# Neighbour scores with four heads as weight columns, a moved transpose, and the scaling of the keys moved off VectorE, in a four-block kernel

**Profiler page.** How to read it: one execution, slowest core, us unless ns; L and a number is a source line. 1 busy time by engine, 2 the same in 40 slices (tenths; PEclk the granted TensorE clock), 3 DMA queues, 4 the chain that set the end, 5 groups by cost and what they waited for, 6 DMA issues and landing times. The chain is left out here.

```text
span 2678.3 us, 48960 instructions
## 1 busy us (share of the span) xinstructions
PE 2291.2 (86%) x18264; PEld 1230.5 (46%) x18264; DVE 1927.2 (72%) x2616; ACT 1678.4 (63%) x3473; POOL 1485.7 (55%) x866
## 2 busy tenths in 40 slices
PE   3676477886986899999999999999999946987697
PEld 1454236753773333333333333333333323874486
DVE  6655796579555687788777787778878469558755
ACT  3554156754872477777777677777777734874595
POOL 3000261046011498989998998899999956015402
PEclk9777688998896799999999999999999968998898
DMA  2100001100200000000000000000000010200111
GB/s 77 42 4 2 27 0 44 36 14 1 57 24 22 1 1 1 1 1 1 1 1 1 1 1 1 1 1 1 1 1 1 1 27 1 61 19 14 22 44 31
DMA packets 37698, 39.12 MB, mean 15 GB/s; under 512 B 14724, under 2 KB 26136, under 8 KB 37464
## 3 DMA queue, kind: packets, MB, share of 16 engines
q1 hardware_dynamic: 37464, 35.98, 5.5%
HBM read 15.52 MB, written 1.05 MB: 6 GB/s over the span
## 5 line engine op out<-in xcount | busy, mean ns | idle before, releaser
L1519 POOL TENSOR_TENSOR bh_acc<-bh_acc,bh_pt 128x1024 f32<-128x1024 f32 x448 | 1058.4, 2363 | 107.3 <-ACT bh_pt L1754 51.5
L1656 DVE TENSOR_REDUCE bh_mx<-bh_psM 128x2 f32<-128x1024 f32 x512 | 622.1, 1215 | 251.9 <-PE bh_psM L1552 251.9
L1754 ACT ACTIVATE bh_pt<-bh_psS 128x1024 f32<-128x1024 f32 x512 | 496.7, 1022 | 275.9 <-PE bh_psS L1567 275.1
L1579 PE MATMUL bh_psO<-bh_pt,bh_v 128*64 128x512 f32 x2048 | 495.8, 605 | 0.0
L1567 PE MATMUL bh_psS<-bh_qT,bh_kT 64*128 64x512 f32 x2048 | 484.2, 592 | 1.4 <-ACT bh_psS L1742 1.4
L1742 ACT COPY bh_psS<-bh_row 128x1024 f32<-128x1024 f32 x321 | 325.0, 1031 | 0.0
L1552 PE MATMUL bh_psM<-bh_kr,bh_qr 64*128 64x512 f32 x1024 | 269.4, 520 | 19.1 <-DVE bh_mx L1656 15.1
L1567 PEld LDWEIGHTS bh_psS<-bh_qT,bh_kT 64*128 64x128 f32 x2048 | 193.8, 186 | 142.3 <-issue 95.8
L1689 DVE COPY bh_psS<-bh_row 128x1024 f32<-128x1024 f32 x191 | 232.7, 1218 | 30.1 <-ACT bh_pt L1754 30.0
L1552 PEld LDWEIGHTS bh_psM<-bh_kr,bh_qr 64*128 64x128 f32 x1024 | 105.5, 187 | 306.3 <-issue 301.8
L1579 PEld LDWEIGHTS bh_psO<-bh_pt,bh_v 128*64 128x64 f32 x2048 | 124.4, 136 | 221.1 <-issue 202.8
(11 more groups left out here) (463 smaller groups left out, 4520.3 us busy)
## 6 DMA issues: line engine op xcount, KB each, us to landing
f_wqkv<-in_wqkv SPq DMA_DIRECT2D x6, 768.0 KB, 4.2
f00b_vs<-f_V SPq DMA_DIRECT2D x32, 128.0 KB, 2.3
f01b_vs<-f_V SPq DMA_DIRECT2D x32, 128.0 KB, 2.3
f10b_vs<-f_V SPq DMA_DIRECT2D x32, 128.0 KB, 2.3
f11b_vs<-f_V SPq DMA_DIRECT2D x32, 128.0 KB, 2.3
g_tab<-in_tables SPq DMA_DIRECT2D x1, 2048.0 KB, 10.0
f_w<-in_w SPq DMA_DIRECT2D x4, 341.0 KB
a_v<-a_v SPq DMA_DIRECT2D x8, 144.0 KB, 2.8
```

The source lines that it names most:

```text
L1519: pool.tensor_tensor(acc[:, j % 2], acc[:, j % 2], pt[:, n % RING], ALU.add).then_inc(k.summed, 1)
L1579: last = pe.matmul(psO[half[h], :], v[:, kt, gr * B_HD:(gr + 1) * B_HD], pt[:, n % RING, h, :], start=kt == 0, stop=kt == KEYS - 1)
L1656: dve.tensor_reduce(mx[:, j % 2, q, :, c], psM[:], axis=AX.X, op=ALU.max).then_inc(k.topped, 1)
L1754: act.activation(pt[:, n % RING], psS[:, 2 * (n % 2):2 * (n % 2) + 2, :], ACT.Exp).then_inc(k.exped, 1)
```

**Starting point.**

| quantity | value |
|---|---|
| median of 3 runs | 2679.17 us (2678.75 to 2681.18) |
| the profiled execution: its own time | 2680.15 us |
| the profiled execution: span on the core | 2678.3 us |
| mean granted TensorE clock | 0.918 of full speed |
| TensorE busy | 2291.2 us, 86% |
| VectorE busy | 1927.2 us, 72% |
| ScalarE busy | 1678.4 us, 63% |
| GpSimd busy | 1485.7 us, 55% |

**Reference program.**

```python
# attention a: 16 heads of 8, every query sees its 32 neighbours on either side
s = einsum('bhsd,bhsd->bhs', qh, k_shifted_by_w) / sqrt(8)     # for w in 0..64
s = s + rel_bias[off + 64]; s = where(inside_the_sequence, s, -inf)
attn = softmax(scores over w); out = sum_w attn[w] * v_shifted_by_w
# (gated with a linear attention, projected, added to x)

# feed-forward block, per layer (two layers, and the block is called twice: four passes)
q, k, v = split(shift_token(x) @ wqkv)                         # 8 heads of 64
q = l2norm(q) * q_scale; k = l2norm(k) * k_scale
q, k = rotary_xpos(q, k)
x = x + local_attention(q * 8, k, v) @ wo                      # windows of 64
x = x + mlp(shift_token(x))
```

**Modification.** It touches two stages. In the neighbour attention the scores of a tile become 16 products: the masked queries of four heads by 32 positions are 128 weight columns, multiplied with the 96 keys of their block, so a partition now stands for (head within its four, query) and a slot of 96 for the block. The bias table is stored once per head in that order and repeated over the blocks in the add; the two mask additions at the ends of the sequence become additions on the 32 outside keys only. The step that turns an output tile (`turn_out`) goes from the end of TensorE's round to the beginning of the next.

In the projection of the feed-forward pass `scale_k` leaves VectorE: heads 0 to 3 are scaled by ScalarE, in four activations, and heads 4 to 7 by GpSimd, in one product. The rotated tiles have three buffers in place of two, and TensorE turns a tile one step later.

```diff
...
 A_HEADS, A_HD = 16, 8
+A_BLOCK = 32
+A_SPAN = A_BLOCK + 2 * HALO_A
+BLOCKS_A = BANK // A_BLOCK
 F_HEADS, F_HD, F_INNER, F_DEPTH = 8, 64, 512, 2
...
                 for i in range(4):
-                    last = act.activation(g.qm[:, i, c * BANK:(c + 1) * BANK], psQ[:, 0, :], ACT.Identity,
+                    last = act.activation(g.qm[:, c * BLOCKS_A:(c + 1) * BLOCKS_A, i, :],
+                                          psQ[:, 0, :].rearrange("p (k r) -> p k r", r=A_BLOCK), ACT.Identity,
                                           bias=shift[:, i:i + 1], scale=gain[:, i:i + 1])
...
                 wait(pe, k.added, 2 * t)
-                for i in range(4):
-                    for b in range(4):
-                        at = t * P + b * W
-                        for q in range(4):
-                            last = pe.matmul(psS[part(b), q, i * N:(i + 1) * N], g.qm[part(q), i, at:at + W],
-                                             g.klocT[part(q), at:at + N], start=True, stop=True)
+                for b in range(4):
+                    at = t * P + b * W
+                    for q in range(4):
+                        last = pe.matmul(psS[:, q, b * N:(b + 1) * N], g.qm[part(q), 4 * t + b].rearrange("p i r -> p (i r)"),
+                                         g.klocT[part(q), at:at + N], start=True, stop=True)
                 last.then_inc(k.scored, 1)
...
                     for b in range(4):
-                        last = pe.matmul(out3[part(b), h, :], pts[0:N, t % 2, h, part(b)], g.v4[0:N, b, t, h, :],
+                        last = pe.matmul(out3[part(b), h, :], pts[0:N, t % 2, h // 4 * 4 + b, part(h % 4)], g.v4[0:N, b, t, h, :],
                                          start=True, stop=True)
...
             for i in range(NT + 3):
+                if 3 <= i:
+                    turn_out(i - 3)
                 if 1 <= i <= NT:
...
                     weigh(i - 1)
-                if 3 <= i:
-                    turn_out(i - 3)
...
                 wait(dve, k.exped, 4 * (t - 2) + 2 * half + 2)
-                ins = dve.tensor_tensor(biased[:, t % 2, cut].rearrange("p (q i) n -> p q (i n)", q=2),
-                                        psS[:, 2 * half:2 * half + 2, 0:4 * N],
-                                        g.relb[:, cut].rearrange("p (q i) n -> p q (i n)", q=2), ALU.add)
-                ins.then_inc(k.added, 1)
+                four = biased[:, t % 2, cut].rearrange("p (q b) n -> p q b n", q=2)
+                dve.tensor_tensor(four, psS[:, 2 * half:2 * half + 2, 0:4 * N].rearrange("p q (b n) -> p q b n", b=4),
+                                  bc(g.relb[:, 2 * half:2 * half + 2], 2, 4), ALU.add).then_inc(k.added, 1)
                 if t in (0, NT - 1):
                     dve.wait_ge(k.added, 2 * t + half + 1)
-                    dve.tensor_tensor(biased[:, t % 2, cut], biased[:, t % 2, cut], bc(g.edge[:, min(t, 1), :], 1, 8), ALU.add)\
-                       .then_inc(k.edged, 1)
+                    outside = four[:, :, 0, 0:HALO_A] if t == 0 else four[:, :, 3, N - HALO_A:N]
+                    dve.tensor_scalar(outside, outside, NEG, None, ALU.add).then_inc(k.edged, 1)
...
         g.v4 = m.sb("v4", [P, 4, NT, A_HEADS, A_HD + 1])
-        g.qm = m.sb("qm", [P, 4, S])
+        g.qm = m.sb("qm", [P, S // A_BLOCK, 4, A_BLOCK])
         g.klocT = m.sb("klocT", [P, S + 2 * HALO_A])
...
         g.KS = m.sb("KS", [P, P])
-        g.relb = m.sb("relb", [P, A_HEADS, A_SPAN])
-        g.edge = m.sb("edge", [P, 2, A_SPAN])
+        g.relb = m.sb("relb", [P, 4, A_SPAN])
         g.hmask = m.sb("hmask", [P, 4])
...
         part_s = m.sb("part_s", [P, 2 * F_INNER])
-        rot = m.sb("rot", [P, 2, 2 * F_INNER])
+        rot = m.sb("rot", [P, 3, 2 * F_INNER])
         kn = m.sb("kn", [P, 2, F_INNER])
...
         H2 = F_HD // 2
+        LOW = F_HEADS // 2
+        CUT = LOW * F_HD
...
-            pipeline(pool, NT, [(norms, 3), (tables, 1)], tail=NT)
+            def scale_high(t, s):
+                wait(pool, k.rn_done, t + 1, base)
+                wait(pool, k.rot_done, t + 1, base)
+                wait(pool, k.turned, t - 1, base)
+                pool.tensor_tensor(kn[:, s, CUT:].rearrange("p (h d) -> p h d", d=F_HD),
+                                   rot[:, t % 3, F_INNER + CUT:].rearrange("p (h d) -> p h d", d=F_HD),
+                                   bc(g.rn[:, t, F_HEADS + LOW:], 2, F_HD), ALU.mult).then_inc(k.k_high, 1)
+
+            pipeline(pool, NT, [(norms, 3), (scale_high, 3), (tables, 1)], tail=NT)
...
                 for j in range(4):
-                    pe.transpose(psR[:, 0, j * P:(j + 1) * P], rot[:, s, j * P:(j + 1) * P], g.ident[:])
-                pe.wait_ge(k.k_scaled, t + 1 + base)
+                    pe.transpose(psR[:, 0, j * P:(j + 1) * P], rot[:, t % 3, j * P:(j + 1) * P], g.ident[:])
+                pe.wait_ge(k.k_low, t + 1 + base)
+                pe.wait_ge(k.k_high, t + 1 + base)
                 wait(pe, k.k_kept, t, base)
...
-            pipeline(pe, NT, [(turn_y, 1), (project, 2), (turn_qk, 4)], tail=NT)
+            pipeline(pe, NT, [(turn_y, 1), (project, 2), (turn_qk, 5)], tail=NT)
             pe.wait_ge(loaded, 16 * len(loads) + 16 * len(loads) * run)
...
-            pipeline(act, NT, [(take_y, 1), (take_qkv, 2), (keep, 4)], tail=NT)
+            def scale_low(t, s):
+                act.wait_ge(k.rn_done, t + 1 + base)
+                act.wait_ge(k.rot_done, t + 1 + base)
+                wait(act, k.turned, t - 1, base)
+                for h in range(LOW):
+                    cut = slice(h * F_HD, (h + 1) * F_HD)
+                    last = act.activation(kn[:, s, cut], rot[:, t % 3, F_INNER + h * F_HD:F_INNER + (h + 1) * F_HD],
+                                          ACT.Identity, bias=g.zcol[:, 0:1],
+                                          scale=g.rn[:, t, F_HEADS + h:F_HEADS + h + 1])
+                last.then_inc(k.k_low, 1)
+
+            pipeline(act, NT, [(take_y, 1), (take_qkv, 2), (scale_low, 4), (keep, 5)], tail=NT)
...
                 dve.wait_ge(k.rot_part, 3 * t + 3 + 3 * base)
-                wait(dve, k.turned, t - 1, base)
-                dve.tensor_tensor(rot[:, s, :], part_c[:], part_s[:], ALU.add).then_inc(k.rot_done, 1)
-
-            def scale_k(t, s):
-                dve.wait_ge(k.rn_done, t + 1 + base)
-                dve.wait_ge(k.rot_done, t + 1 + base)
-                wait(dve, k.turned, t - 1, base)
-                dve.tensor_tensor(kn[:, s, :].rearrange("p (h d) -> p h d", h=F_HEADS),
-                                  rot[:, s, F_INNER:].rearrange("p (h d) -> p h d", h=F_HEADS),
-                                  bc(g.rn[:, t, F_HEADS:], 2, F_HD), ALU.mult).then_inc(k.k_scaled, 1)
-
-            pipeline(dve, NT, [(sums, 2), (rotate, 2), (scale_k, 3)], tail=NT)
+                wait(dve, k.turned, t - 2, base)
+                dve.tensor_tensor(rot[:, t % 3, :], part_c[:], part_s[:], ALU.add).then_inc(k.rot_done, 1)
+
+            pipeline(dve, NT, [(sums, 2), (rotate, 2)], tail=NT)
...
     band0 = np.where((c2 >= HALO_F) | (np.arange(P)[:, None] >= HALO_F), band, f(NEG)).astype(f)
-    edge = np.zeros((P, 2, A_SPAN), f)
-    edge[:A_BLOCK, 0, :HALO_A] = NEG
-    edge[P - A_BLOCK:, 1, A_SPAN - HALO_A:] = NEG
     hmask = (np.arange(D)[:, None] // A_HD % 4 == np.arange(4)[None, :]).astype(f)
-    return {"tables": tab, "bandmask": np.stack([band, band0], 1), "edge": edge, "hmask": hmask}
+    return {"tables": tab, "bandmask": np.stack([band, band0], 1), "hmask": hmask}
...
     rows = rel_bias[at]
-    return np.ascontiguousarray(np.where(inside[:, :, None], rows, np.float32(NEG)).transpose(0, 2, 1))
+    rows = np.where(inside[:, :, None], rows, np.float32(NEG)).transpose(0, 2, 1)
+    heads = np.arange(P)[:, None] // A_BLOCK + 4 * np.arange(4)[None, :]
+    return np.ascontiguousarray(rows[np.arange(P)[:, None], heads])
...
```

More of the change, by code:

```diff
@@ L429, in __init__ @@
         self.finished = sem("finished")
-A_BLOCK = 32
-A_SPAN = A_BLOCK + 2 * HALO_A
 def a_band_phase(nc, g, k):
@@ L779, in attention_a @@
         bo = m.sb("bo", [P, D])
-        ahead = [(g.edge[:], dram["edge"]), (g.relb[:], dram["relb"]),
+        ahead = [(g.relb[:], dram["relb"]),
                  (wg1[:], dram["wg1"].rearrange("(c p) n -> p c n", p=P)), (wg2[:], dram["wg2"]), (wo[:], dram["wo"]),
@@ L834, in __init__ @@
         self.rn_done = sem("rn_done")
-        self.k_scaled = sem("k_scaled")
+        self.k_low = sem("k_low")
+        self.k_high = sem("k_high")
         self.turned = sem("turned")
```

**Predicted.** ScalarE and TensorE taking turns were taken to bound the neighbour attention, VectorE the projection's step; 2679 - 45 - 36 = 2598 us, range 2565 to 2635.

**After the run.**

| | before | after |
|---|---|---|
| median | 2678.96 us (2675.95 to 2681.18, 4 runs) | 2567.12 us (2565.68 to 2571.38, 4 runs) |
| span of the profiled execution | 2678.3 us | 2563.8 us |
| mean granted TensorE clock | 0.918 | 0.938 |

What follows compares the result with a forecast made beforehand.

Steps and rivals of the forecast that it cites:

- 45 us in the neighbour attention: Neighbour attention: ending ScalarE's 58.2 us idle time and shrinking the scores gains 45 us, after TensorE takes some back.
- 36 in the projection: Projection: 0.55 to 0.8 us a tile over 64 tiles, 35 to 51 us, less a little for the longer pipeline: 36.
- The first half of the step: Projection: VectorE sets the 5.85 us step without a gap; without the 1.14 us key scaling its step would be 4.7.
- The second half: Projection: GpSimd, with the added 0.85 us product, becomes the longest at some 5.0 to 5.3 us a tile.
- the turn of the output held ScalarE: Neighbour attention: ScalarE idles 58.2 us at the copy into winT for TensorE's turn; moving the turn removes this.
- some of the gain would be taken back: Neighbour attention: TensorE, binding the round, takes some gain back, leaving 45 of the 58 us.
- TensorE then binds the round: Neighbour attention: after the change TensorE binds the round, with VectorE close behind.
- the scores of a tile would halve: Neighbour attention: scores, 2.40 us of TensorE's round, should take about half if the four row groups overlap.
- The way to a slower kernel: Serial score products take back 45 us and GpSimd stalls VectorE's rotations, 64 x 0.4 more: about 2705 us, chance 0.04.

**Why the prediction was right, and which term was mis-sized.**

The main cause of the outcome: of 112 us, 62 come from the projection of the feed-forward pass and 49 from the neighbour attention. With the neighbour attention changed and the projection left as it was, the kernel took 2629.5 us; what is left to 2567.1 us is the projection's. The forecast was 2598 us, from 45 us in the neighbour attention and 36 in the projection; the measured time lies 2 us above the lower end of its range, so the range held only just.

The projection was forecast at 36 us, and this is the mis-sized term. The first half of the step was right: VectorE worked without a gap (85.62 of 86.20 us), so taking the scaling of the keys off it shortens every tile. With only the buffers and the lag changed and the scaling left on VectorE, nothing was gained (2632.7 against 2629.5 us). The second half failed: that GpSimd, with the added product, would be the longest at 5.0 to 5.3 us a tile. It took the price of that product from GpSimd's rotation tables, 0.85 us, and added 2.92 for the power, 0.85 for the tables and 0.4 for clipping and handover. Measured, the product takes 0.61 us, the tables 0.73 and clipping and handover 0.28, so that GpSimd needs 4.54 us, fits inside VectorE's step, and that step stays the longest at 4.72 us (70.26 of 70.80 us busy). What leaves VectorE in each tile is then worth, from the first rotation to the last of a pass (86.2 us, or 5.75 a tile, against 70.8, or 4.72), 15.4 us, and 62 in four passes. How close GpSimd is was shown by giving it all eight heads: its product then took 1.04 to 1.36 us in all but one tile, it was busy for 72.95 of 75.50 us, and 30 us were lost.

The 0.85 us of the tables was a duration under contention, and so was the 1.2 us of the scaling on VectorE. Both ran at the same time in the kernel before, each with its inputs in SBUF. The scaling alone took 683 ns, as the smallest of its 16 in a pass shows, against a median of 1211, and the tables alone 722 against 852 (after the change, away from the scaling, 723 to 733):

```profile
L911 POOL TENSOR_TENSOR f00q_tabw<-g_tab,f_sc x16: 722/852/860, 321.4 to 406.8; 128x256 f32<-128x256 f32 x16
...
L1006 DVE TENSOR_TENSOR f00q_kn<-f00q_rot,f_rn x16: 683/1211/1221, 336.7 to 418.7; 128x512 f32<-128x512 f32 x16
```

So of the 0.24 us by which the product was priced too high, about half was contention (0.85 against 0.73) and half that the product itself is cheaper than the tables (0.61 against 0.73). By the same reading about half of what left VectorE was work, and the other half was waiting; no run took the overlap alone away. The Trainium skill, page "SBUF — State Buffer", section "Who interferes with whom", says that a VectorE instruction with two SBUF inputs contends with a GpSimd instruction that reads SBUF. The trace agrees: 683 against 1211 ns here, and after the change, where GpSimd's products fall beside VectorE's sum of squares, one input only, that sum keeps its 1.21 us.

The neighbour attention was forecast at 45 us and gave 49.4. That the turn of the output held ScalarE was right: moved alone, it took the idle time in front of the copy into `winT` from 58.2 to 4.4 us and gave 23 us. That some of the gain would be taken back was right too: with both parts ScalarE's wait for the turned probabilities grew from 7.8 to 15.9 us. That TensorE then binds the round is not shown: over 125 to 190 us TensorE is busy for 52.6 us, VectorE for 53.5 and ScalarE for 54.4, so none of the three fills the 65.

That the scores of a tile would halve, if the four row groups overlap, did not come out; whether they overlap no run separates. In all they went from 2.30 us a tile to 1.49, since all 64 products together took 36.8 us over the 16 tiles and the 16 products 23.8:

```profile
L485 PE MATMUL aw_psS<-a_klocT,a_qm 32*32 32x96 f32 x2048 | 36.8, 331 | 12.8 <-issue 4.4 <-PEq L245 4.4 <-DVE aw_biased L538 4.0
```

The 2.40 us of the forecast and the 1.15 us of the fastest tiles after are taken at different clocks, 0.50 and 1.00 of full speed (third number from the end):

```profile
176.35:178.75 2.40, 2.40 (x130) 1.95 (x130) 1.14 (x3) 1.81 (x7) 0.00 (x0) 0.50 0.03 7
```

```profile
143.91:145.06 1.15, 1.15 (x33) 0.98 (x32) 1.15 (x3) 1.15 (x5) 0.00 (x0) 1.00 0.00 0
```

At the same clock the 16 products save less: 2.04 us against 2.40 at 0.50, and 1.15 against 1.69 at 1.00. The rest of 2.40 to 1.15 is the clock.

What the forecast did not see is that the two parts need each other. The 16 products alone gave 10 us, since ScalarE and TensorE still took turns, the granted clock fell from 0.71 to 0.63, and a tile's scores took 2.04 us. The moved turn alone made TensorE the limit, and its stretches of short products then lost 29.8 us to pauses without a wait (13.1 in the kernel before); with 16 products 9.3 were left. Alone the two parts sum to 33 us, together they give 49.

The way to a slower kernel that was named, serial score products and VectorE's rotations stalled by GpSimd, did not come about: the scores became shorter, and the rotations kept 1.23 us. Its sum was not consistent either: it names 0.85 us a tile and adds 0.4, where 64 x 0.85 would be 54 us.

**What to carry to other kernels.**

Before work goes to another engine, price it from a duration that is free of contention: look at the minimum and the median of a group, not the mean, when two engines that share a path overlap. Compare times of TensorE at the same granted clock, or a clock that rose passes for work that shrank. When one engine stands idle at the end of its round for another, look first at where in the other's list the releasing step stands: moving one step gave 23 us here without any work less. Two changes in one loop can be worth more together than apart, so test each alone and both, or the smaller one looks hardly worth its trouble (10 us here, and 26 us once the order was mended: 2655.8 to 2629.5).

**What the runs showed of the hardware.**

Long stretches of very short products can leave TensorE idle with no wait that the profile shows. With the turn of the output moved alone and the 64 products kept, pauses of up to 1.4 us stood inside the scores and of up to 2.1 us inside the weighing. From 125 to 190 us of that trace TensorE ran 2218 passes, and the instruction queue moved 17 packets, 0.28 MB, about 16 KB each:

```profile
q8 instruction: 17, 0.28, 1.6%
```

The pauses lie at a fixed distance. Between 102 and 211 us every pause of more than 0.3 us stands 126 to 128 passes behind the one before, or twice that, whether it falls into scores, turns or weighing. Two such distances (start, duration, engine, line, the passes after the x, the pause in brackets) are 2 + 8 + 116 = 126 and 12 + 1 + 8 + 106 = 127 passes:

```profile
143.13 0.35 PE L485 MATMUL aw_psS<-a_klocT,a_qm 32*32 32x96 f32 x2 [1.43 <-issue]
143.41 1.08 PE L494 MATMUL aw_psT<-g_ident,aw_probs 128*96 128x128 f32 x8
144.41 1.16 PE L506 MATMUL aw_psO<-a_v,aw_pts 96*32 96x9 f32 x116
146.87 0.30 PE L506 MATMUL aw_psO<-a_v,aw_pts 96*32 96x9 f32 x12 [1.30 <-issue]
147.10 0.33 PE L514 MATMUL aw_psW<-g_ident,aw_on 128*128 128x128 f32 x1
147.26 1.04 PE L494 MATMUL aw_psT<-g_ident,aw_probs 128*96 128x128 f32 x8
148.23 1.50 PE L485 MATMUL aw_psS<-a_klocT,a_qm 32*32 32x96 f32 x106
150.62 0.42 PE L485 MATMUL aw_psS<-a_klocT,a_qm 32*32 32x96 f32 x22 [0.88 <-issue]
```

The queue's packets come in the same measure, 17 for 2218 passes, one for 130. So the pauses go with the count of instructions and not with one kind of product.

The Trainium skill, page "Runtime: NRT & Kernel Launch", section "Instruction fetch mechanics", says that instructions are refilled in blocks of 16 KiB and that the cost of crossing a block is mostly hidden. The size of the packets agrees; if the pauses are the refill, its cost was not hidden here. The fixed distance speaks for it, and so does that leaving out half of the weighing halved them, from 29.8 to 14.5 us, though those inside the untouched scores fell by only a quarter. Why a refill would take longer than the 126 passes, no run shows.

Shorter work can come with a lower granted clock: with the 16 products alone TensorE had less to do between its pauses of 1.98 us, the clock over 125 to 190 us went from 0.71 to 0.63, and most tiles' scores took 2.04 us at 0.50, where the same products take 1.15 at 1.00. That the shorter work is the cause was not tested.

GpSimd is slowed as VectorE is when both read SBUF: with all eight heads on GpSimd its 128x512 product took 1.04 us clear of VectorE's rotation and 1.36 us beside it, and ended 0.9 us after the rotation did.
